# Three recurrent LSTM products in plain float32, and new orders for all engines

**Profile.** How to read it: one execution, slowest core, us unless ns; L and a number is a source line. 1 busy time by engine, 2 the same in 40 slices (tenths; PEclk the granted TensorE clock), 3 DMA queues, 4 the chain that set the end, 5 groups by cost and what they waited for, 6 DMA issues and landing times.

```text
span 121.5 us, 2228 instructions; the slowest of 8 cores (118.6 to 121.5 us)
## 1 busy us (share of the span) xinstructions
PE 112.2 (92%) x777; PEld 105.0 (86%) x777; DVE 94.3 (78%) x272; ACT 80.3 (66%) x209; POOL 25.3 (21%) x38
## 2 busy tenths in 40 slices
PE   6879999999999999999999999999698999999930
PEld 2579999788998999999999999999587998999920
DVE  0133449999999999998788678778898999787872
ACT  4003479668987959776756557666649869968740
POOL 1000059920025000300000000000066062005950
PEclk9999998899999999888888888888899999999998
DMA  3899981000000000000000000000000000000162
GB/s 94 226 304 262 299 311 70 0 0 0 0 8 3 0 0 0 5 0 0 0 0 0 0 0 5 0 0 0 0 5 0 3 0 0 3 5 0 43 214 88
DMA packets 3610, 5.92 MB, mean 49 GB/s; under 512 B 528, under 2 KB 2064, under 8 KB 3472
## 3 DMA queue, kind: packets, MB, share of 16 engines
q1 hardware_dynamic: 3456, 5.66, 15.3%
q10 hardware_dynamic: 144, 0.13, 0.3%
HBM read 4.74 MB, written 1.05 MB: 48 GB/s over the span
## 4 chain that ended last, share of the span: by engine, by line
PE 69%; DVE 15%; DMA 4%; ACT 4%; POOL 3%; issue 1%; SPq 1%; POOLq 1%; DVEq 0%
PE bank L726 66%; DMA weight_xT_sb<-weight_x_t 4%; ACT gate L555 2%; DVE cell L656 2%; POOL hidden_lo L387 2%; PE bank L798 1%; DVE y L696 1%; DVE affine L590 1%; DVE final L669 1%; POOL rstd L481 1%; DVE state_lo L641 1%; DVE state_hi L669 1%; ACT state_hi L517 1%; DVE projected L636 1%; PE bank L735 1%
## 5 line engine op out<-in xcount | busy, mean ns | idle before, releaser
L555 ACT ACTIVATE gate<-bank,gate_bias 128x256 f32<-128x256 f32 (+2 forms) x92 | 41.1, 522 | 9.6 <-PE bank L726 9.6
L726 PE MATMUL bank<-state_hi,wih_hi 128*128 128x256 f32 (+2 forms) x92 | 27.9, 323 | 0.0
L726 PE MATMUL bank<-state_hi,wih_lo 128*128 128x256 f32 (+2 forms) x92 | 27.6, 320 | 0.0
L481 POOL TENSOR_TENSOR rstd<-rstd,neg_half 128x2 f32<-128x2 f32 x16 | 11.0, 694 | 53.9 <-DVE rstd L411 53.7
L726 PEld LDWEIGHTS bank<-state_hi,wih_hi 128*128 128x128 f32 x92 | 18.9, 205 | 0.5
L726 PEld LDWEIGHTS bank<-state_hi,wih_lo 128*128 128x128 f32 x92 | 18.9, 205 | 0.5
L726 PE MATMUL bank<-state_lo,wih_hi 128*128 128x256 f32 (+2 forms) x92 | 18.2, 323 | 0.3 <-DVE state_lo L641 0.3
L541 ACT ACTIVATE gate<-cell 128x256 f32<-128x256 f32 (+2 forms) x26 | 12.1, 470 | 9.0 <-DVE cell L661 7.1
L726 PE MATMUL bank<-hidden_hi,whh_hi 128*128 128x256 f32 (+1 forms) x56 | 16.1, 309 | 0.0
L726 PE MATMUL bank<-hidden_hi,whh_lo 128*128 128x256 f32 (+1 forms) x56 | 16.0, 307 | 0.0
L726 PEld LDWEIGHTS bank<-state_lo,wih_hi 128*128 128x128 f32 x92 | 14.5, 205 | 1.0 <-DVE state_lo L641 0.5
(11 more groups left out here) (91 smaller groups left out, 215.1 us busy)
## 6 DMA issues: line engine op xcount, KB each, us to landing
x<-wih_t SPq DMA_DIRECT2D x4, 256.0 KB, 7.1
x_sb<-x SPq DMA_DIRECT2D x1, 1024.0 KB, 11.7
out<-y SPq DMA_DIRECT2D x8, 128.0 KB, 2.1
weight_xT_sb<-weight_x_t SPq DMA_DIRECT2D x3, 256.0 KB, 5.9
mixed_probT<-whh_t SPq DMA_DIRECT2D x3, 256.0 KB, 8.2
third_sb<-third SPq DMA_DIRECT2D x1, 448.0 KB, 9.7
weight_xT_sb<-weight_x_t SPq DMA_DIRECT2D x1, 192.0 KB, 2.9
first_sb<-first ACTq DMA_DIRECT2D x1, 128.0 KB, 3.1
```

The source lines that it names most:

```text
L481: ins = tt(columns_of, columns_of, neg_half[:, 0:b - a], ALU.pow)
L555: act.activation(gate_tile(n, gate), gate_psum(n, gate), ACT.Tanh, bias=gate_bias[:, w:w + 1], scale=(1.0 if gate == GG else 0.5) * (1.0 i ...
L726: return nc.tensor.matmul(dst, lhsT, rhs, start=start, stop=stop)
```

**Timings so far.**

| what | before |
| --- | --- |
| time, median of 3 | 123.39 us (123.37 to 130.35) |
| profiled execution | 123.29 us, span of its slowest core (core 5) 121.5 us |
| spans of the 8 cores | 118.6 to 121.5 us |
| mean granted TensorE clock, cores 0 to 3 / 4 to 7 (medians) | 0.993 / 0.930 |
| PE busy | 112.2 us, 92% of the span |
| DVE busy | 94.3 us, 78% |
| ACT busy | 80.3 us, 66% |
| POOL busy | 25.3 us, 21% |
| chain that ended last | PE 69%, DVE 15%, DMA 4%, ACT 4%, POOL 3% |
| one remainder of a weight (wih_lo, 512 columns) on DVE | 0.60 us |

**Reference program.**

```python
# per batch b: x is (T=128, D=128); adj is (128, 128)
h = relu(adj @ (x @ Wg0 + bg0))
h = relu(adj @ (h @ Wg1 + bg1))
for p in range(1, 5):                     # "skip" p
    nw = T // p
    wins = h[:, :nw * p].reshape(B * nw, p, H)
    # an LSTM of p steps over each window, zero initial state
    #   g = x_t @ Wih.T + h @ Whh.T + bias;  i, f, gg, o = split(g, 4)
    #   c = sigmoid(f) * c + sigmoid(i) * tanh(gg);  h = sigmoid(o) * tanh(c)
    h[:, p - 1::p][:, :nw] = last_hidden_state(wins)
x = layernorm(x + h)
# masked attention over the 128 rows (Q, K, V, softmax, Wo), residual,
# mixing with the children by adj, then
x = layernorm(x + mixed)
```

**Patch.**

- The recurrent products of steps 21, 24 and 25 (the last step of skip 4 for the first half, the last two for the second) become job HF: one float32 product per gate with the unsplit weights (`raw_hh`) and the unsplit state (`fresh`), in place of HH and HL, three fp32r products per gate. Steps 20, 23 and 24 then have no HI and no LO job.
- All four orders of jobs, the list of banks and the order of the stores are new. Among it: the attention groups now start with 0 and 1 in place of 2; the job `aff` (three instructions for the attention's weights) is cut in two, `as` and `aff`, and both stand later on DVE; POOL's remainders `wlo:5` and `wlo:3` and the state's `LO:12` stand on DVE now, and `LO:9` and `LO:15` on POOL.

```diff
PE_ORDER = """
-XW:0 XW:1 AGG1:0 AGG1:1 HW:0 XW:2 HW:1 AGG2:0 AGG1:2 XW:3 AGG2:1 HW:2 IH:1 IL:1 AGG1:3 AGG2:2 IH:0 HW:3 IL:0 IH:2
-AGG2:3 IL:2 IH:6 IL:6 IH:3 IL:3 IH:7 IH:4 IL:4 IH:5 HH:7 IH:8 IL:7 HL:7 IL:8 IL:5 HH:5 HL:5 IH:10 IL:10 IH:9 IH:11
-IL:11 IL:9 HH:9 HL:9 IH:12 IL:12 HH:11 HL:11 IH:13 IL:13 HH:13 HL:13 IH:14 IH:15 IL:14 IL:15 HH:14 HL:14 IH:16 HH:16
-IL:16 HL:16 IH:17 IH:18 IL:18 IH:20 IL:17 HH:17 HL:17 IH:19 IL:19 HH:19 HL:19 IL:20 FOLD:0 IH:22 IL:22 IH:23 IL:23
-HH:20 HL:20 HH:23 HL:23 IH:21 IH:24 IL:21 HH:21 HL:21 IL:24 HH:24 HL:24 MT:0 LNT:2 IH:25 LNT:1 LNT:3 LNT:0 IL:25 HH:25
-HL:25 XT:2 RES:2 VAL:2 KQ:2 XT:1 XT:0 RES:0 SCORE:2 VAL:1 XT:3 LNT:6 LNT:5 LNT:7 KQ:1 KQ:3 LNT:4 KQ:0 RES:1 VAL:3 MA:2
-SCORE:3 SCORE:0 XT:5 OUT:2 SCORE:1 XT:6 VAL:0 XT:7 KQ:5 KQ:6 KQ:7 XT:4 SCORE:5 VAL:7 KQ:4 SCORE:7 MA:3 SCORE:6 MA:0
-VAL:4 SCORE:4 VAL:5 MA:1 RES:3 OUT:0 OUT:1 MA:5 RES:5 OUT:3 OUT:5 MA:7 VAL:6 RES:7 OUT:7 MA:4 RES:4 MA:6 OUT:4 RES:6
-OUT:6
+XW:0 XW:1 AGG1:0 AGG1:1 HW:0 XW:2 HW:1 XW:3 AGG2:0 AGG2:1 AGG1:2 AGG1:3 IH:1 IL:1 HW:3 IH:0 IL:0 HW:2 AGG2:3 IH:6 IL:6
+AGG2:2 IH:3 IH:2 IL:3 IL:2 IH:7 IH:4 HH:7 IL:4 IL:7 HL:7 IH:5 IH:10 IH:8 IL:10 IL:5 IL:8 IH:9 HH:5 HL:5 IH:11 IL:9
+IL:11 HH:9 HL:9 HH:11 HL:11 IH:12 IL:12 IH:13 IL:13 IH:14 HH:13 HL:13 IL:14 IH:15 IL:15 IH:16 IL:16 HH:14 HL:14 HH:16
+HL:16 IH:17 IL:17 IH:18 IH:19 IL:18 IL:19 HH:17 HL:17 HH:19 HL:19 IH:21 IH:20 IL:20 IL:21 HH:20 HL:20 IH:22 IH:23 MT:0
+IL:22 IL:23 HF:21 HH:23 HL:23 IH:25 IH:24 LNT:0 IL:24 FOLD:0 LNT:1 HF:24 LNT:2 LNT:3 IL:25 XT:0 RES:0 RES:1 XT:1 HF:25
+VAL:1 KQ:0 VAL:0 XT:3 KQ:1 SCORE:0 XT:2 LNT:7 SCORE:1 LNT:6 KQ:2 KQ:3 LNT:4 LNT:5 VAL:3 SCORE:2 MA:0 XT:7 SCORE:3
+VAL:2 KQ:7 VAL:7 MA:1 OUT:0 XT:6 SCORE:7 RES:3 XT:4 RES:2 OUT:1 KQ:6 MA:2 XT:5 KQ:4 SCORE:6 KQ:5 VAL:6 SCORE:4 SCORE:5
+MA:7 MA:3 OUT:2 VAL:4 RES:7 OUT:7 OUT:3 MA:6 VAL:5 RES:6 MA:5 MA:4 OUT:6 RES:4 OUT:4 RES:5 OUT:5
 """
 DVE_ORDER = """
-z1:0 z1:1 z2:0 z1:2 z2:1 gb:0 l2:1 z2:2 z1:3 wlo:1 aff:0 C:1 l2:0 l2:2 z2:3 H:1 HI:1 LO:1 mix:0 C:0 l2:3 C:2 HI:0 H:0
-C:6 LO:0 H:2 HI:6 HI:2 C:3 H:6 C:4 LO:2 HI:4 HI:3 H:4 H:3 TI:7 LO:3 C:8 TI:5 H:8 TF:7 TF:5 C:5 C:7 HI:8 H:5 HI:5 HI:7
-LO:8 C:10 H:7 LO:5 LO:7 HI:10 H:10 TI:9 LO:10 TF:9 C:12 C:9 H:12 HI:12 TF:11 TI:11 HI:9 C:11 H:9 H:11 HI:11 LO:9 TF:13
-TI:13 C:13 LO:11 HI:13 H:13 LO:13 C:15 H:15 HI:15 TF:14 TI:14 LO:15 C:14 mask:0 H:14 HI:14 TF:16 LO:14 TI:16 C:16
-HI:16 H:16 C:18 LO:16 H:18 HI:18 LO:18 TI:17 TF:17 C:17 HI:17 H:17 TF:19 LO:17 TI:19 C:19 HI:19 H:19 C:22 LO:19 HI:22
-H:22 LO:22 TI:20 TF:20 C:20 TI:23 HI:20 TF:23 H:20 C:23 LO:20 fold:0 HI:23 H:23 LO:23 TI:21 TF:21 C:21 mt:0 H:21 TI:24
-TF:24 y1:2 C:24 st1:2 ep1:2 HI:24 H:24 y1:0 y1:1 st1:0 ep1:0 st1:1 ep1:1 y1:3 st1:3 ep1:3 nm1:1 TF:25 TI:25 C:25 nm1:3
-H:25 sc:2 y1:6 y1:5 st1:5 y1:7 iv:2 ep1:5 st1:6 pr:2 y1:4 ep1:6 st1:7 nm1:5 ep1:7 st1:4 sc:3 ep1:4 nm1:7 sc:0 sc:1
-iv:3 pr:3 nm1:4 va:0 iv:0 sc:5 st2:2 pr:0 sc:7 sc:6 iv:5 va:7 iv:1 pr:1 ep2:2 pr:5 iv:7 sc:4 pr:7 st2:0 va:4 iv:4
-ep2:0 st2:1 ep2:1 st2:3 st2:5 ep2:3 ma:7 ep2:5 iv:6 pr:4 st2:7 ma:4 ep2:7 nm2:1 nm2:3 st2:4 ep2:4 st2:6 ep2:6 nm2:4
-nm2:6
+z1:0 z1:1 z2:0 z2:1 z1:2 z1:3 l2:1 gb:0 wlo:1 l2:0 C:1 z2:3 H:1 HI:1 z2:2 LO:1 C:0 mix:0 l2:2 l2:3 C:6 wlo:3 H:0 HI:6
+HI:0 C:3 H:6 LO:0 C:2 HI:3 H:2 H:3 HI:2 LO:3 C:4 LO:2 TI:7 HI:4 H:4 TF:7 C:10 C:8 HI:10 C:7 HI:8 TF:5 H:10 TI:5 H:8
+LO:8 C:5 HI:7 LO:10 H:5 HI:5 H:7 LO:5 LO:7 TI:11 TF:11 TF:9 TI:9 C:12 C:11 C:9 H:12 HI:12 HI:11 LO:12 H:9 HI:9 H:11
+LO:11 mask:0 TI:13 TF:13 C:13 C:15 HI:13 H:13 HI:15 LO:13 H:15 wlo:5 as:0 TI:14 TF:14 C:14 TI:16 HI:14 TF:16 H:14 C:16
+LO:14 HI:16 H:16 LO:16 C:18 aff:0 HI:18 H:18 LO:18 TI:17 TF:17 TF:19 TI:19 C:19 C:17 HI:19 H:19 LO:19 HI:17 H:17 LO:17
+TI:20 TF:20 C:20 mt:0 H:20 C:22 HI:22 H:22 LO:22 TF:21 TI:21 C:21 TI:23 H:21 TF:23 C:23 y1:0 H:23 st1:0 y1:1 ep1:0
+st1:1 ep1:1 nm1:0 TI:24 TF:24 C:24 y1:3 H:24 st1:3 y1:2 ep1:3 fold:0 st1:2 nm1:3 ep1:2 TI:25 TF:25 C:25 nm1:2 H:25
+sc:0 y1:7 st1:7 sc:1 ep1:7 iv:0 y1:6 pr:0 y1:4 nm1:7 st1:4 st1:6 ep1:4 iv:1 ep1:6 sc:2 y1:5 va:3 nm1:6 sc:3 st1:5
+ep1:5 iv:2 nm1:4 sc:7 va:7 st2:0 nm1:5 ep2:0 va:2 iv:3 ma:2 iv:7 pr:7 pr:3 sc:6 sc:4 va:6 sc:5 iv:6 st2:1 pr:6 ma:7
+ep2:1 iv:5 st2:7 st2:2 ep2:2 iv:4 ep2:7 pr:4 st2:3 ep2:3 ma:5 nm2:2 st2:6 ep2:6 st2:4 ep2:4 st2:5 ep2:5 nm2:4 nm2:5
 """
...
 POOL_ORDER = """
-wlo:0 wlo:2 wlo:4 wlo:6 wlo:5 wlo:3 LO:6 LO:4 LO:12 rs1:2 LO:24 rs1:0 rs1:1 rs1:3 rs1:5 rs1:6 rs1:7 rs1:4 rs2:0 rs2:1
-rs2:2 rs2:5 rs2:3 rs2:7 rs2:4 rs2:6
+wlo:0 wlo:2 wlo:4 wlo:6 LO:6 LO:4 LO:9 LO:15 rs1:0 rs1:1 rs1:3 rs1:2 rs1:7 rs1:6 rs1:4 rs1:5 rs2:0 rs2:1 rs2:2 rs2:7
+rs2:3 rs2:6 rs2:4 rs2:5
 """
 
 
...
         BANK_USES += [(GATE_STAGES[gates[0]], n) for gates in banks_of(n)]
-    elif name not in ("IL", "HH", "HL", "OUT"):
+    elif name not in ("IL", "HH", "HL", "HF", "OUT"):
         BANK_USES.append((name, n))
-    if name == "HL" or name == "IL" and first_step(n):
+    if name in ("HL", "HF") or name == "IL" and first_step(n):
         for gate in gates_of(n):
             TURNS.setdefault(GATE_PRODUCTS[gate], []).append(n)
 
...
-STORES = [0, 5, 1, 2, 3, 7, 4, 6]
+STORES = [2, 1, 7, 0, 3, 6, 4, 5]
...
 
 
 def is_split(step):
 
-    p, _, s = step
-    return not (p == MAX_SKIP and s == p - 1)
+    return ("HI", LSTM.index(step)) in POSITION
 
...
                     return cp(gate_bias[:, GG:n_gates:4], bias_sum[:, GG:n_gates:4])
-                if stage == "aff":
+                at = THIRD.index("WqT") * 128
+                plain = by_batch(third_sb[:, at:at + 3 * 128])
+                if stage == "as":
 
 
 
                     dve.wait_ge(third_loaded, 16)
                     dve.wait_ge(columns_loaded, 16)
-                    at = THIRD.index("WqT") * 128
-                    plain = by_batch(third_sb[:, at:at + 3 * 128])
                     end("affsum", dve.reduce_sum(affine_sum[:], plain, AX.X))
                     dve.wait_ge(done["affsum"], 1)
-                    end("affshift", tt(affine_shift[:], qkv_bias, affine_sum[:], ALU.subtract))
-                    dve.wait_ge(done["affshift"], 1)
+                    return tt(affine_shift[:], qkv_bias, affine_sum[:], ALU.subtract)
+                if stage == "aff":
+                    dve.wait_ge(done["as"], nth("as", 0))
                     return stt(out=by_batch(affine[:]), in0=over_columns(affine_shift, (0, 3)), scalar=1.0 / D, in1=plain,
                                op0=ALU.mult, op1=ALU.add)
...
 
+            def full_products(k, before):
+
+                for gate in gates_of(k):
+                    at = ((LSTM[k][0] - 2) * 4 + gate) * 128
+                    ins = mm(gate_psum(k, gate), raw_hh[:, at:at + 128], at_group(fresh, before, T // 2), False,
+                             gate == gates_with(k, gate)[-1])
+                    ins.then_inc(done[GATE_PRODUCTS[gate]], 1)
+
             def graph_groups(k):
...
                     before = LSTM.index((p, c, s - 1))
-                    if stage == "HH":
+                    if stage == "HF":
+                        pe.wait_ge(done["H"], nth("H", before))
+                        full_products(k, before)
+                    elif stage == "HH":
                         pe.wait_ge(done["HI"], nth("HI", before))
                         rounded_products(k, whh, at_group(hidden[0], k, T // 2), False)
...
-                if stage in ("IH", "IL", "HH", "HL"):
+                if stage in ("IH", "IL", "HH", "HL", "HF"):
...
```

More of the change, by code:

```diff
@@ L73 @@
+ep2:1 iv:5 st2:7 st2:2 ep2:2 iv:4 ep2:7 pr:4 st2:3 ep2:3 ma:5 nm2:2 st2:6 ep2:6 st2:4 ep2:4 st2:5 ep2:5 nm2:4 nm2:5
 """
 ACT_ORDER = """
[L75 to L83, removed]
+g1:0 g1:1 whi:0 h2:1 whi:1 g1:3 whi:2 h2:0 g1:2 Gi:1 Gg:1 Go:1 TC:1 Gg:0 whi:6 Gi:0 whi:4 h2:3 Go:0 Gg:6 whi:3 h2:2
@@ new lines @@
+Gi:6 TC:0 Go:6 TC:6 Gi:3 Gg:3 Gg:2 Gi:2 Go:3 TC:3 Go:2 TC:2 Gi:4 Gg:4 Go:4 Gf:7 Gi:7 Gg:7 whi:5 TC:4 Gg:10 Gi:10 Go:10
+Gg:8 Go:8 Gi:8 TC:10 Go:7 TC:8 Gf:5 Gg:5 Gi:5 TC:7 Go:5 TC:5 Gi:9 Go:9 Gg:9 Gf:9 Gi:11 Gg:11 Gf:11 Go:11 Gi:12 Gg:12
+Go:12 TC:12 TC:9 TC:11 Gi:13 Go:13 Gf:13 Gg:13 Gi:15 Gg:15 Go:15 TC:13 TC:15 Gg:14 Gi:14 Gf:14 Go:14 Gi:16 Gg:16 TC:14
+Gf:16 Go:16 TC:16 Gi:18 Gg:18 Go:18 TC:18 Gi:17 Gf:17 Gg:17 Gi:19 Gf:19 Gg:19 Go:19 Go:17 TC:19 TC:17 Gi:20 Gg:20
+Gf:20 Go:20 TC:20 Gg:22 Gi:22 Go:22 TC:22 Gg:21 Gf:21 Gi:21 Go:21 Gg:23 Gi:23 TC:21 Gf:23 Go:23 TC:23 Gg:24 Gi:24
@@ L84 @@
+Gf:24 Go:24 nm1:1 TC:24 xt:0 xt:1 Gg:25 Gi:25 Gf:25 Go:25 kq:0 va:1 TC:25 kq:1 xt:3 xt:2 ex:0 kq:2 kq:3 va:0 ex:1 ma:0
+xt:7 pr:1 ex:2 kq:7 ma:1 ex:3 xt:6 pr:2 xt:4 ex:7 kq:6 xt:5 kq:4 kq:5 ex:6 nm2:0 ma:3 ex:5 va:4 pr:5 ex:4 nm2:1 ma:6
+va:5 ma:4 nm2:7 nm2:3 nm2:6
 """
 POOL_ORDER = """
-wlo:0 wlo:2 wlo:4 wlo:6 wlo:5 wlo:3 LO:6 LO:4 LO:12 rs1:2 LO:24 rs1:0 rs1:1 rs1:3 rs1:5 rs1:6 rs1:7 rs1:4 rs2:0 rs2:1
-rs2:2 rs2:5 rs2:3 rs2:7 rs2:4 rs2:6
+wlo:0 wlo:2 wlo:4 wlo:6 LO:6 LO:4 LO:9 LO:15 rs1:0 rs1:1 rs1:3 rs1:2 rs1:7 rs1:6 rs1:4 rs1:5 rs2:0 rs2:1 rs2:2 rs2:7
@@ L129 @@
         BANK_USES += [(GATE_STAGES[gates[0]], n) for gates in banks_of(n)]
```

(15 more changed lines are left out.)

**Effect.** The edit saved 3.2% of the run time.

The new kernel takes 119.28 us (median of 4, 119.02 to 121.64) against 123.38 us before: a ratio of 0.9676, with a 95% interval of 0.9609 to 0.9742, so 3.2% faster. The profiled execution took 119.03 us.

The account below looks back on a forecast made before the run. The prediction took TensorE to bound the kernel, almost never resting from about 7 to 114 us. Its terms, 1.6 + 0.3 + 0.2 = 2.1 us, led from 123.39 to about 121.3 us, with a range of 119.3 to 123.4 us.

Parts of the forecast that it names:

- TensorE bounds the kernel: From about 7 to 114 us TensorE almost never rests, and the chain of waits lies on it for 69% of the span.
- the plain products take 1.6 us off TensorE: In the last LSTM steps a gate costs 0.27 us in place of 0.40, so 12 gates give 1.6 us.
- the last step loses its wait for GpSimd's remainder: The last step's wait, 0.70 us in the chain, goes; TensorE partly filled it with other work, so 0.3 us counted.
- VectorE had room where the rounded and rest passes fall away: From 70 to 88 us VectorE is busy 14.5 of 18 us; losing three rounded and two rest passes adds no term.
- the orders bring 0.2 us: Affine fold leaves VectorE ahead of its full stretch, 21 to 48 us; 0.60 us weight remainders enter; 0.2 us counted.
- The danger that I named: TensorE waits for evictions in attention, or VectorE for two weight remainders at the LSTMs' start: three or four give 125 us.

**Why the prediction was right in direction and half right in size.**

The prediction was 121.3 us, 2.1 us faster, with a range of 119.3 to 123.4; the kernel took 119.28 us, 4.1 us faster, at the range's lower edge. The main cause of the measured gain is the new orders, in two ways. They take the affine fold (three VectorE instructions that prepare the attention's weights) out of the front, where it stood ahead of work that TensorE waited for and, on some cores, ahead of the arrival of its own weights. And they make VectorE the engine that the last LSTM steps hang on, so that the passes that the plain products save there count. With the new orders and the old split products the kernel took 120.75 us against 123.01 before (ratio 0.981); with the plain products alone, in the old orders, 123.16 us (ratio 1.0008). Of the first gain 0.3 us lie on cores at full clock, which means a mean granted clock above 0.985 (118.8 to 118.5 us), and 2.0 us in the slowest core's distance from them (2.45 to 0.45 us). The plain products, put on top of the new orders, bring 2.0 us more on the cores at full clock (118.5 to 116.5) and 1.5 us in the time.

- That TensorE bounds the kernel: right. It was busy 108 to 112 us of the 119 to 121 before, and what moved the time were its waits.
- That the plain products take 1.6 us off TensorE: wrong, and this was the largest term. I took a 256-column float32 product for one record of the trace, 0.218 us. It is two: four gates are eight records. One step costs 1.65 to 1.83 us in the new kernel against 1.47 us split at the same clock, so the term has the other sign, 0.2 to 0.4 us more for each of three steps. I had also priced it at a granted clock of 0.81, which only four cores of that one execution had.
- That the last step loses its wait for GpSimd's remainder, 0.3 us: the wait did go, but in the old orders it only paid for part of the longer products; that kernel's full-clock cores ended at 119.0 us against 118.8.
- That VectorE had room where the rounded and rest passes fall away, so that they bring nothing: right for the old order, wrong for the new. There the first layer norm is woven between the last LSTM steps, VectorE is on the path, and putting the passes back gave it 2.0 us more work and the cores 2.0 us more time (118.5 against 116.5 us), with TensorE waiting 0.8 us for the norm's output on VectorE, 0.7 us for its part on ScalarE (0.2 in the new kernel) and 0.6 us for the rounded states. The products pay through VectorE, not through TensorE.
- That the orders bring 0.2 us: the fold does stand in VectorE's way, but the size was far off. I counted what it frees on VectorE, not what TensorE waited behind it. With the fold alone moved back, TensorE's wait in the front fell from 1.10 us to 0.60 or less, the full-clock cores gained 0.6 us, and the median time went from 123.01 to 121.88 us. Over the whole kernel the waits of TensorE fell from 3.4 to 1.0 us, and an undisturbed core ends 2.3 us earlier.
- What the sum did not have at all: the distance of the slowest core. The time is that of the slowest of eight cores, and in the median it lay 2.45 us behind the full-clock ones before (121.25 and 118.8) and 0.95 us in the new kernel (117.45 and 116.5), which is 1.5 us of the gain. In the traces such a core is late for two reasons together. The fold waited on it for its weights (1.01 us in one core), so that TensorE waited 1.9 us in place of 1.1; and from about there TensorE was granted half its clock for 3.4 us. A core with the long wait alone was 1.4 us late, a core with both 2.6 us, so the longer wait and the half clock cost about the same. With the jobs up to LSTM step 12 (the front) in the new orders and all later ones (the back) in the old, no core of 40 was low (a mean granted clock of 0.985 or less), and the other way round 14 of 72 were, which is what ties it to the front.
- The danger that I named, new waits in the attention or for the two weight remainders at the start, did not come: the new kernel's longest waits, from 15 to 113 us, are 0.5, 0.3 and 0.2 us. Such waits did come where an old back was put behind the new front (1.4 us at the seam).

So the right direction was in part luck. The term of 1.6 us that carried the forecast was not there, and the gain came from terms that I had put at 0.2 us and at nothing.

The front's and the back's share of the 2.3 us of an undisturbed core are not separate terms. The new back brings 0.7 us behind the old front, and the new front 1.6 us more once the new back follows; behind the new front the old back loses 0.8 us. Which move inside the front brings the 1.6 us was tried only for the fold, 0.6 us; the rest of it stays open. That a long wait is what makes the clock fall rests on which profiled cores fell and on kernels with the old and the new front; no wait was put alone into the new kernel. And it stays open how many of the low cores of the executions without a trace fell in the front: of the six falls that were profiled, three stand at the front's wait and three at about 7.5 us, at the wait for the input. The new front was not aimed at those, and why it had only 1 low core of 104 in all is not shown.

**What to carry to other kernels.**

Before pricing a product by its records, divide the records by the products that the code issues: a float32 one here is two. Count an order by what TensorE waits, not by what the busy engine does. Lay a late core beside a good one and look for the first instruction that started late: here it was a job that stood ahead of its own weights' arrival, and on eight cores a delay that hits one core in five sets the time almost always. Then look at the granted clock in the windows behind the longest wait. A change that brings nothing by itself can be worth its full price once another has moved the bound to the engine that it relieves, so test the parts in both surroundings.

**What was not expected of the hardware.**

A fall to half clock did not follow from the program alone. Of five cores with front waits of 1.78 to 2.31 us three fell, for 3.4 us each, from 25.2, 26.5 and 26.7 us, and two with the longest wait, 2.31 us, did not; no core with the common wait of 1.1 us fell there.

One die stood at a granted clock of 0.81, cores 4 to 7 from 49 to 88 us, in the profiled execution of the kernel before and in none of the seven others. Cores 4 and 5 alone had it from 18 to 23 us too. The Trainium skill ("TensorE: Matmul & The Clock Gate", Seeing it yourself, in the note on the peak-current limiter) tells of a peak-current limiter that takes a whole die to 13/16, 1.95 GHz, under dense matmuls on three or more of its cores; the trace agrees in the value, and in the die from 49 us on. It differs in that two cores had it alone from 18 to 23 us, and in that the other die and seven executions of nearly the same work had none.

Some of VectorE's operations on two tensors were slow while GpSimd worked: the affine fold took 1.58 us for 384 columns while GpSimd worked on the weight remainders and 0.55 us where GpSimd rested, and the first cell update took 1.76 us beside GpSimd and 0.69 us in the new kernel, whose timeline (core 0) has this, with GpSimd done at 19.3 us:

```profile
17.99 1.28 POOL L465 TENSOR_TENSOR whh_lo<-mixed_probT,whh_hi 128x512 fp32r<-128x512 f32 x1 [4.98 <-ACT whh_hi L493]
...
20.08 0.69 DVE L654 SCALAR_TENSOR_TENSOR cell<-gate 128x512 f32<-128x512 f32 x1 [0.95 <-ACT gate L552]
```

Not every such pair slows VectorE. In core 0 of before a weight remainder on VectorE took its usual time in the midst of GpSimd's work, and it was GpSimd's operation from 18.4 us that took 1.82 us, where those before and behind it took 1.29:

```profile
18.40 0.68 DVE L630 TENSOR_TENSOR wih_lo<-x,wih_hi 128x512 fp32r<-128x512 f32 x1
```

The Trainium skill ("GPSIMD Engine Reference", Specifications) has the two engines contend for an SBUF interface when VectorE reads two SBUF inputs; by that rule, the trace agrees. No experiment here took GpSimd's work away alone.
